# Edge aggregation of a graph network with every tile its own sum: 1632 tiles padded to 128 edges per row block in place of 1664 padded in pairs

## The chip, the cores and the metric

The kernel runs on one core of a Trainium2 chip, in one launch. The metric is the time of one execution on the device in microseconds (us), as the median of several runs; lower is better. The engines are named as the profile names them: PE is TensorE (PEld its weight loads), DVE is VectorE, ACT is ScalarE, POOL is GpSimd, SP is SyncE. A "q" behind an engine's name means its sequencer, which does the register work and hands the rest to the engine.

## The reference, cut to what matters

A network of two layers over 6250 nodes with 256 features. Each layer adds a graph attention over 200000 edges (`src`, `dst`), a mixing block and a feed-forward block to `x`. The change touches the graph attention alone. In both layers it has this form:

```python
score[e, h] = leaky_relu(own[src[e], h] + other[dst[e], h])      # 4 heads
w[e, h]     = exp(score[e, h] - bound[src[e], h])
out[n, h,:] = sum over edges e with src[e] == n of w[e, h] * feat[dst[e], h, :]
den[n, h]   = sum over the same edges of w[e, h]
```

In layer 0 a row of `feat` has 64 numbers that all four heads share (a table row of 68 with the four scores); in layer 1 it has 256 (a table row of 260). Four heads of 64 weighted features and four weights make the 260 columns that are summed in either layer.

## The kernel before, in words

**Blocks, tiles, pairs.** The nodes are cut into 49 row blocks of 128 (`NT`). `stage_sort` (L138) sorts the edges by source on the chip and pads the edges of each row block to a multiple of `UNIT`, which is 256 here. So two consecutive tiles of 128 edges, a pair, always belong to one row block. There are 1664 tiles and 832 pairs; `g.pair_block` holds the row block's number of every pair (one row of int32 on one partition). At the end of the sort PE counts, in two matmuls of 416 columns (L310), how many blocks end before each pair, and DVE turns the counts into the numbers (L454).

**One step.** `stage_aggregate` (L458) runs once in each layer: 208 steps of `KT` = 8 tiles, four steps to a turn, 52 turns. A step has these parts:

- POOL (L539): eight indirect DMAs, each gathering 128 table rows for one tile into `got`, a ring of four steps. The gather of a step waits until DVE has scaled the step four before it.
- SP (L554): the list of the tiles' rows, spread to all partitions (`spread`).
- DVE one_hot (L640) and one_hot_t (L649): the two 0/1 matrices of the step's eight tiles.
- PE score (L601): 24 small matmuls that fetch each edge's own score from its row block, ahead by two steps; it needs the block numbers.
- DVE exponents (L659 to L668), then ACT's exponential (L571, L574).
- DVE scale (L680): features times weights, 128 x 2048.
- PE sum (L614): for each tile the 0/1 matrix times the weighted rows, 128 x 260 f32; a call is two MATMUL instructions in the trace. The two tiles of a pair accumulate in one PSUM bank; the pairs take two banks in turn (`p % 2`), and a pair waits until DVE has added the one before the last.
- DVE add (L688): the pair's sum is added to `acc` at the columns of its row block. Each addition waits for the one before it and for PE.

**The order on each engine** is written out by hand. DVE, in step r: read four block numbers (L505); scale(r); add the second half of step r-1 (HIGH, two pairs); one_hot(r+1); one_hot_t(r+2); exponents(r+1); add the first half of step r (LOW, two pairs). PE: sum LOW of r; score(r+2), with a reading of four block numbers ahead of it; sum HIGH of r.
**The guest.** In layer 0 a second job, `BallMix` (L1103), shares the steps: one of 50 node tiles per turn. Its DVE parts stand at fixed places: `vector_first` after the HIGH additions (steps 0 and 3 of a turn), `vector_then` after the LOW additions (steps 3 and 0; the longest, a reciprocal of 3.35 us at L1305, in step 0). Its PE parts stand between score and sum HIGH. The last two turns have little or none of it; they are unrolled in Python, as the first two are.

The lines of the sum on PE and of the addition on DVE:

```python
for p in half:
    if not (first and r == 0 and p < 2):
        pe.wait_ge(added, i * KP + (p - 1))
    for k in (2 * p, 2 * p + 1):
        last = nc.tensor.matmul(ps_g[:, p % 2, 0:AW], hot[:, r % 2, k, :], weighted[:, r % 2, k, :],
                                start=(k == 2 * p), stop=(k == 2 * p + 1))
    last.then_inc(summed, 1)
```

```python
for p, b in zip(half, blocks):
    dve.wait_ge(summed, i * KP + p + 1)
    if not (first and r == 0 and p == 0):
        dve.wait_ge(added, i * KP + p)
    nc.vector.tensor_tensor(acc[:, ds(b * AW, AW)], acc[:, ds(b * AW, AW)], ps_g[:, p % 2, 0:AW], ALU.add).then_inc(added, 1)
```

## Time and profile before

| | |
|---|---|
| median of 3 runs | 7889.38 us (7887.55 to 7889.97) |
| profiled execution | 7881.56 us |
| its span, first to last instruction | 7879.9 us |
| mean granted PE clock | 0.808 of full |
| first gather of layer 0, last gather of layer 1 | 730.1 us, 6485.3 us |
| aggregation of layer 0, of layer 1 | about 730 to 2955 us, 4413 to 6527 us |

The span is 1.7 us less than the profiled execution's own time, and that is 7.8 us under the median. The two aggregations are the stretches in which POOL is busy with gathers. In the profile an engine's register instructions are not part of its busy time, so a reading of block numbers shows as idle time "issue" ahead of the instruction that follows it. A granted clock of 1.0 is 2.4 GHz, 0.5 is 1.2 GHz.

### The profile page before, as it was taken

What the parts mean: (1) busy time and instruction counts of PE and PEld (TensorE: products, weight loads), DVE (VectorE), ACT (ScalarE), POOL (GpSimd) and SP (SyncE); (2) the same over time, 40 slices, a digit from 0 to 9 for tenths busy, and PEclk for the clock granted to TensorE, in tenths of its full rate; (3) what the DMA queues carried; (4) which work ended last, traced back from release to release, by engine and by line L of the source; (5) the groups of instructions that cost most, each with busy time, mean ns of one, the idle gap of its engine ahead of it and who ended that gap; (6) DMA issues with size and microseconds to landing.
All of it is one profiled execution on the core that took longest, in us unless ns stands there. A gap on an engine that the chain in (4) does not pass through costs nothing. (4 is left out here: it accounts for less than half of the span.)

```text
span 7879.9 us, 120018 instructions
## 1 busy us (share of the span) xinstructions
PE 5711.8 (72%) x28170; PEld 4102.0 (52%) x28171; DVE 4394.6 (56%) x8623; ACT 1486.5 (19%) x4255; POOL 3530.4 (45%) x3902
## 2 busy tenths in 40 slices
PE   1128777777787873299279777777777764899998
PEld 1124666666666653166136555555555542666665
DVE  8955777777777766222452566666666657211111
ACT  4120222222222212022012100000000001233332
POOL 0002777777777750511511577777777770100000
PEclk8558888888888885699599877777777777699999
DMA  3020222222222251311210345444444461000000
GB/s 113 0 53 20 55 54 56 55 53 54 54 54 53 53 45 33 136 64 61 71 40 0 94 131 132 132 132 133 131 133 131 132 115 40 9 4 8 8 4 33
DMA packets 344680, 528.01 MB, mean 67 GB/s; under 512 B 106860, under 2 KB 197939, under 8 KB 344603
## 3 DMA queue, kind: packets, MB, share of 16 engines
q0 software_dynamic: 148480, 319.45, 18.5%
q1 hardware_dynamic: 196122, 207.67, 9.0%
q8 instruction: 32, 0.52, 0.0%
q14 instruction: 46, 0.37, 0.0%
HBM read 463.93 MB, written 62.89 MB: 67 GB/s over the span
## 5 line engine op out<-in xcount | busy, mean ns | idle before, releaser
L539 POOL DMA_INDIRECT got<-table,st_idx x3328 | 3183.4, 957 | 1291.0 <-issue 987.9
L614 PE MATMUL ps_sum<-weighted,hot 128*128 128x260 f32 x6656 | 2172.8, 486 | 362.1 <-DVE acc L688 356.7
L614 PEld LDWEIGHTS ps_sum<-weighted,hot 128*128 128x128 f32 x6656 | 1548.1, 244 | 852.0 <-DVE acc L688 512.8
L680 DVE TENSOR_TENSOR weighted<-got,ps_weight 128x2048 f32<-128x2048 f32 x416 | 951.8, 2288 | 803.1 <-issue 801.1
L601 PE MATMUL ps_score<-score_split,hot_t 128*128 x9984 | 686.4, 174 | 682.0 <-DVE z L668 655.9
L601 PEld LDWEIGHTS ps_score<-score_split,hot_t 128*128 128x128 bf16 x9984 | 546.6, 98 | 968.9 <-issue 860.1
L688 DVE TENSOR_TENSOR acc<-acc,ps_sum 128x260 f32 x1664 | 705.6, 424 | 276.5 <-DVE acc L688 145.3
L571 ACT ACTIVATE ps_weight<-z 128x32 f32<-128x32 f32 x416 | 83.6, 201 | 3174.2 <-DVE z L668 3174.2
L2769 DVE SCALAR_TENSOR_TENSOR x_res<-ps_yf,comb,x_res 128x256 f32 x392 | 189.8, 484 | 828.9 <-PE ps_yf L2685 701.6
L640 DVE TENSOR_TENSOR hot<-ps_score,row_loc 128x1024 f32<-128x1024 f32 x416 | 506.8, 1218 | 7.0
L2668 PE MATMUL ps_hf<-xt,ws_f 128*128 (+1 forms) x896 | 348.5, 542 | 19.3 <-DMA ws_f<-in_L_ffn_Wo_dram 19.3
L2685 PE MATMUL ps_yf<-ws_f,h2t 128*128 128x256 f32 x1568 | 347.7, 379 | 0.8 <-ACT h2t L2724 0.8
L2668 PE MATMUL ps_hf<-h1t,ws_f 128*128 128x448 f32 x896 | 346.0, 539 | 0.9 <-ACT h1t L2724 0.9
L2685 PEld LDWEIGHTS ps_yf<-ws_f,h2t 128*128 128x128 f32 x1568 | 298.2, 190 | 59.2 <-issue 20.2
L2668 PEld LDWEIGHTS ps_hf<-xt,ws_f 128*128 128x128 f32 x896 | 171.5, 192 | 187.3 <-issue 144.2
L2724 ACT ACTIVATE h2t<-ps_hf,own_scale 128x448 f32<-128x448 f32 x224 | 162.0, 723 | 508.3 <-PE ps_hf L2668 508.3
L2668 PEld LDWEIGHTS ps_hf<-h1t,ws_f 128*128 128x128 f32 x896 | 170.4, 190 | 149.9 <-issue 124.7
L1935 POOL DMA_DIRECT2D slots_out<-y_e x108 | 58.4, 541 | 400.9 <-DVE y_e L2018 400.9
L902 POOL PARTITION_ALL_REDUCE allmax<-colmax x1 | 0.5, 472 | 522.0 <-DVEq L1001 522.0
L1482 PE MATMUL ps_x<-ident,xs 128*128 128x128 f32 x400 | 111.1, 373 | 166.4 <-DVE xs L1513 162.8
L1491 PE MATMUL ps_r<-wl,st 128*128 128x8 f32 (+2 forms) x800 | 210.3, 381 | 6.1 <-DVE row L1534 0.7
L649 DVE TENSOR_SCALAR hot_t<-spread,lane 128x1024 bf16<-128x1024 bf16 x416 | 205.8, 495 | 12.8 <-DMA spread<-row_list 12.5
(430 smaller groups left out, 7015.5 us busy)
## 6 DMA issues: line engine op xcount, KB each, us to landing
spread<-row_list SPq DMA_DIRECT2D x416, 256.0 KB
got<-table,st_idx POOLq DMA_INDIRECT x3328
slots_in<-nought SPq DMA_DIRECT2D x1, 13824.0 KB
xin_e<-slots_in SPq DMA_DIRECT2D x108, 128.0 KB, 2.0
slots_out<-y_e POOLq DMA_DIRECT2D x108, 128.0 KB, 2.0
table<-row SPq DMA_DIRECT2D x50, 130.0 KB, 2.0
ball_rows<-xt SPq DMA_DIRECT2D x2, 3200.0 KB, 18.8
mix_xin<-ball_rows SPq DMA_DIRECT2D x50, 128.0 KB, 2.1
```

The lines of the kernel that those rows point to most:

```text
L539: pool.indirect_dma_start(got[:, r, k, :], None, table, bass.IndirectOffsetOnAxis(ap=st_idx[:, r, k:k + 1], axis=0))\
L601: last = nc.tensor.matmul(scores[:, k, :], hot_t[:, r % 2, k, :], split[:, :, :, :].rearrange("p t a c -> p (t a c)")[:, ds(b * (PARTS * S ...
L614: last = nc.tensor.matmul(ps_g[:, p % 2, 0:AW], hot[:, r % 2, k, :], weighted[:, r % 2, k, :], start=(k == 2 * p), stop=(k == 2 * p + 1))
L640: nc.vector.tensor_tensor(hot[:, r % 2, :, :], count_to.unsqueeze(1).to_broadcast([P, KT, P]), g.row_loc[:, ds(i * KT, KT)].unsqueeze(2).t ...
L649: nc.vector.tensor_scalar(hot_t[:, r % 2, :, :].rearrange("p k n -> p (k n)"), spread[:, r % SPREAD_RING, :], g.lane[:, 0:1], None, ALU.is ...
L680: nc.vector.tensor_tensor(out, v, w, ALU.mult).then_inc(scaled, 1)
L688: nc.vector.tensor_tensor(acc[:, ds(b * AW, AW)], acc[:, ds(b * AW, AW)], ps_g[:, p % 2, 0:AW], ALU.add).then_inc(added, 1)
L1491: last = nc.tensor.matmul(ps_r[:, r, 0:width], st[:, r, c, :], wl[:, c, :], start=(c == 0), stop=(c == 1))
L2668: last = nc.tensor.matmul(ps_h[:, j, 0:HW], ws[:, par, l, c, f * P:(f + 1) * P], rhs(c, hf), start=(c == 0), stop=(c == 1))
L2685: last = nc.tensor.matmul(ps_y[:, k % 4, 0:D], h2[:, c, k * P:(k + 1) * P], ws[:, par, 2, c, :], start=(c == 0), stop=(c == 1))
L2724: nc.scalar.activation(h[:, f, hf * HW:(hf + 1) * HW], ps_h[:, j, 0:HW], ACT.Relu, bias=own_s[:, par, 1, l, f:f + 1], scale=own_s[:, par, ...
L2769: nc.vector.scalar_tensor_tensor(xr, ps_y[:, k % 4, 0:D], comb[:, ds(t * 8 + pair * 2 + par, 1)], xr, ALU.mult, ALU.add).then_inc(y_used, 1)
```

## The change

Three things change together.

1. `UNIT` is 128: the edges of a row block are padded to a multiple of 128. There are then 1632 tiles, 204 steps, 51 turns. The sorted arrays keep their size of 1664 columns under a new name (`SORTED`).
2. A tile is a unit of its own: its own PSUM sum (start and stop on one call), its own addition to `acc`, its own block number. `g.pair_block` has 1632 numbers, and a step reads eight of them on PE and eight on DVE, LOW and HIGH are four units each. The counting at the end of the sort becomes four matmuls of 408 columns, in the PSUM tensor of the keys.
3. On DVE the reading of the block numbers stands behind `scale` in the program and no longer ahead of it.

With 51 turns only one turn follows the guest's 50 tiles; the loop runs from 2 to `TURNS - 1`, and the guest's last copy is made in the last turn.

```diff
-UNIT = 2 * P
-TILES = -(-((E + NT * (UNIT - 1)) // UNIT) * 2 // (STEP_RING * KT)) * STEP_RING * KT
-PAIRS = TILES // 2
+UNIT = P
+TILES = -(-((E + NT * (UNIT - 1)) // UNIT) // (STEP_RING * KT)) * STEP_RING * KT
+SORTED = -(-TILES // P) * P
...
-    g.pair_block = sbp("pair_block", [1, PAIRS], I32)
+    g.pair_block = sbp("pair_block", [1, TILES], I32)
...
-                for c in range(2):
-                    last = nc.tensor.matmul(ps_b[:, c, 0:PAIRS // 2], g.ones[0:NT, :],
-                                            past[:, c * (PAIRS // 2):(c + 1) * (PAIRS // 2)], start=True, stop=True)
+                pe.wait_ge(list_kept, len(LISTS))
+                for c in range(4):
+                    last = nc.tensor.matmul(ps[:, c, 0:TILES // 4], g.ones[0:NT, :],
+                                            past[:, c * (TILES // 4):(c + 1) * (TILES // 4)], start=True, stop=True)
...
-    KP = KT // 2
+    KP = KT
...
-                with eng.Fori(2, guest.TILES_) as turn:
-                    one_turn(turn, False, False)
-                for turn in range(guest.TILES_, TURNS - 1):
+                with eng.Fori(2, TURNS - 1) as turn:
                     one_turn(turn, False, False)
...
-                    b = blocks[k // 2]
+                    b = blocks[k]
...
-                    for k in (2 * p, 2 * p + 1):
-                        last = nc.tensor.matmul(ps_g[:, p % 2, 0:AW], hot[:, r % 2, k, :], weighted[:, r % 2, k, :],
-                                                start=(k == 2 * p), stop=(k == 2 * p + 1))
-                    last.then_inc(summed, 1)
+                    nc.tensor.matmul(ps_g[:, p % 2, 0:AW], hot[:, r % 2, p, :], weighted[:, r % 2, p, :],
+                                     start=True, stop=True).then_inc(summed, 1)
...
+                    scale(turn, r)
                     if first and r == 0:
                         blocks = (None,) * len(HIGH) + tuple(blocks_of(i * KP, len(LOW), DVE))
                     else:
                         blocks = blocks_of(i * KP - len(HIGH), KP, DVE)
-                    scale(turn, r)
...
                 if last:
+                    if guest is not None:
+                        guest.vector_first(dve, turn + 1, 0)
```

## Rows read from the trace of the kernel before

**Rows 1.** The page: busy tenths of DVE and POOL in 40 slices of the span

```profile
DVE  8955777777777766222452566666666657211111
...
POOL 0002777777777750511511577777777770100000
```

**Rows 2.** Layer 1, 4600 to 6200 us: groups by line (count, busy us, mean ns, idle before)

```profile
L539 POOL DMA_INDIRECT got<-table,st_idx x1274 | 1213.5, 953 | 388.0 <-issue 388.0
...
L680 DVE TENSOR_TENSOR weighted<-got,ps_weight 128x2048 f32<-128x2048 f32 x159 | 363.8, 2288 | 319.7 <-issue 319.7
L688 DVE TENSOR_TENSOR acc<-acc,ps_sum 128x260 f32 x636 | 269.5, 424 | 74.0 <-DVE acc L688 60.4 <-PE ps_sum L614 9.1
```

**Rows 3.** Layer 1, 4600 to 6200 us: waits (us in total, times, longest)

```profile
PE ps_score L601 <- DVE z L668: 296.0, 159, 4.1
DVE z L659 <- DMA got<-table,st_idx: 188.8, 157, 2.8
```

**Rows 4.** Layer 0, 1140 to 2740 us: groups by line

```profile
L539 POOL DMA_INDIRECT got<-table,st_idx x1207 | 1155.0, 957 | 445.1 <-issue 345.9 <-DVE weighted L680 88.3 <-ACT st_idx L566 11.0
...
L680 DVE TENSOR_TENSOR weighted<-got,ps_weight 128x2048 f32<-128x2048 f32 x151 | 345.5, 2288 | 284.0 <-issue 284.0
L688 DVE TENSOR_TENSOR acc<-acc,ps_sum 128x260 f32 x602 | 255.5, 424 | 127.9 <-PE ps_sum L614 65.5 <-DVE acc L688 48.8
```

**Rows 5.** Layer 1, DVE's timeline over one step (start, us, line, idle before)

```profile
4832.88 2.29 DVE L680 TENSOR_TENSOR weighted<-got,ps_weight 128x2048 f32<-128x2048 f32 x1 [1.91 <-issue]
4835.08 0.42 DVE L688 TENSOR_TENSOR acc<-acc,ps_sum 128x260 f32 x1
4835.71 0.43 DVE L688 TENSOR_TENSOR acc<-acc,ps_sum 128x260 f32 x1 [0.21 <-DVE acc L688]
...
4840.57 0.42 DVE L688 TENSOR_TENSOR acc<-acc,ps_sum 128x260 f32 x1 [0.22 <-DVE acc L688]
4842.90 2.29 DVE L680 TENSOR_TENSOR weighted<-got,ps_weight 128x2048 f32<-128x2048 f32 x1 [1.91 <-issue]
```

**Rows 6.** One reading of four numbers, L505 from 4840.5 to 4842.9 us (ns min/median/max)

```profile
L505 DVEq SEQ_ASSERT  x4: 23/23/23, 4841.9 to 4842.7; - x4
L505 DVEq TENSOR_LOAD <-pair_block x1: 962/962/962, 4840.7 to 4840.7; - x1
```

**Rows 7.** Loads of line L505 by count: two numbers on DVE, then all of DVE, of PE

```profile
L505 DVEq TENSOR_LOAD <-pair_block x1: 557/557/557, 747.4 to 747.4; - x1
...
L505 DVEq TENSOR_LOAD <-pair_block x418: 521/965/997, 747.4 to 6523.3; - x140
L505 PEldq TENSOR_LOAD <-pair_block x416: 327/332/343, 732.5 to 6494.6; - x139
```

**Rows 8.** A load of one number, in the expert stage at 3306.3 us, and DVE's timeline there

```profile
L1917 DVEq TENSOR_LOAD <-tile_expert x1: 302/302/302, 3306.3 to 3306.3; - x1
...
3306.31 0.69 DVE L2010 TENSOR_TENSOR h_e<-ps_he,b1s 128x512 f32<-128x512 f32 x1 [26.72 <-PE ps_he L1958]
```

**Rows 9.** PE's sums (L614) at the low clock, 4832.0 to 4833.0, and at the high clock, 4835.5 to 4837.0

```profile
L614 PE MATMUL ps_sum<-weighted,hot x3: 641/642/797, 4831.8 to 4832.8; 128*128 128x260 f32 x3
...
L614 PE MATMUL ps_sum<-weighted,hot x7: 382/383/487, 4835.6 to 4837.0; 128*128 128x260 f32 x7
```

**Rows 10.** Windows: engines' busy time, granted PE clock, DMA share, GB/s

```profile
1140.00:2740.00 1600.00, 1271.07 (x8032) 1024.36 (x8031) 1167.98 (x1952) 452.82 (x1544) 1154.95 (x1207) 0.86 0.27 54
4600.00:6200.00 1600.00, 1215.69 (x6365) 862.24 (x6365) 1000.17 (x1908) 73.65 (x477) 1212.33 (x1274) 0.75 0.49 132
```

**Rows 11.** Layer 0, DVE's timeline: an addition that waited for PE

```profile
1630.75 0.43 DVE L688 TENSOR_TENSOR acc<-acc,ps_sum 128x260 f32 x1 [0.45 <-PE ps_sum L614]
```

**Rows 12.** Layer 0, 730 to 2800 us: groups by line, two of the guest's on PE

```profile
L1183 PE MATMUL ps_mix<-bd,mix_ut 128*128 128x128 f32 x576 | 110.4, 345 | 0.0
...
L1209 PE MATMUL ps_mix<-ident,mix_o 128*128 128x128 f32 x188 | 38.0, 340 | 0.0
```

**Rows 13.** End of the sort, 446 to 460 us: groups by line

```profile
L310 PE MATMUL ps_pairs<-past,ones 49*128 49x416 f32 x4 | 3.1, 938 | 1.1 <-DVE past L452 1.1
...
L454 DVE TENSOR_SCALAR pair_block<-ps_pairs 1x832 int32<-1x832 f32 x1 | 1.0, 1014 | 3.2 <-PE ps_pairs L310 3.2
```

More of the change, by code:

```diff
@@ L131 @@
 LAST_KEY = KEY_BASE | ((64 * P - 1) << COL_BITS) | (NPAD - 1)
-GROUPS = TILES // P
+GROUPS = SORTED // P
 LISTS = ((0, 4), (4, 8), (8, 12), (12, 13))
 LOW_G = 8
-assert GROUPS * P == TILES and N <= 64 * P and NPAD <= 1 << COL_BITS and EJ + 2 * NT <= TILES
+assert GROUPS * P == SORTED and N <= 64 * P and NPAD <= 1 << COL_BITS and EJ + 2 * NT <= SORTED
 def stage_sort(nc, g, x, src, dst, ctx, slots_in):
@@ L144, in sbp @@
         return ctx.enter_context(nc.sbuf_tensor(name, shape, dt))
-    g.col_idx = sbp("col_idx", [P, TILES], I32)
-    g.row_loc = sbp("row_loc", [P, TILES])
-    g.pair_block = sbp("pair_block", [1, PAIRS], I32)
-    SPANS = ((0, LOW_G * P), (LOW_G * P, TILES))
+    g.col_idx = sbp("col_idx", [P, SORTED], I32)
+    g.row_loc = sbp("row_loc", [P, SORTED])
+    g.pair_block = sbp("pair_block", [1, TILES], I32)
+    SPANS = ((0, LOW_G * P), (LOW_G * P, SORTED))
     CHUNKS = (((0, 4), (4, 8)), ((8, 12), (12, 13)))
@@ L156, in negative @@
         b = k - 7
-        return ((n >> b) ^ ((TILES - 1) >> b if b >= 7 else 0)) & 1 == 1
+        return ((n >> b) ^ ((SORTED - 1) >> b if b >= 7 else 0)) & 1 == 1
     def sign_runs(k, lo, hi):
@@ L176, in stage_sort @@
         dsts = sb("dsts", [P, EJ], I32)
-        keys = [sb("keys_a", [P, TILES]), sb("keys_b", [P, TILES])]
+        keys = [sb("keys_a", [P, SORTED]), sb("keys_b", [P, SORTED])]
         junk = sb("below_sign", [P, 2, EJ], BF16)
@@ L193, in stage_sort @@
         end_col = sb("end_col", [NT, P])
-        pair_no = sb("pair_no", [NT, PAIRS])
-        past = sb("past", [NT, PAIRS])
+        pair_no = sb("pair_no", [NT, TILES])
+        past = sb("past", [NT, TILES])
         ps = own.enter_context(nc.psum_tensor("ps_keys", [P, 4, 512], F32))
@@ L200, in stage_sort @@
         ps_t = own.enter_context(nc.psum_tensor("ps_ends", [P, 512], F32))
-        ps_b = own.enter_context(nc.psum_tensor("ps_pairs", [P, 2, 512], F32))
         cleared, loaded, iotas, counted = sem("last_cleared"), sem("edges_loaded"), sem("sort_iotas"), sem("blocks_counted")
@@ L244, in _ @@
                 nc.gpsimd.iota(padded[:, :, :], pattern=[[1, NT], [0, 2]], base=0, channel_multiplier=0).then_inc(iotas, 1)
-                nc.gpsimd.iota(pair_no[:, :], pattern=[[1, PAIRS]], base=0, channel_multiplier=0,
+                nc.gpsimd.iota(pair_no[:, :], pattern=[[1, TILES]], base=0, channel_multiplier=0,
                                allow_small_or_imprecise_dtypes=True).then_inc(iotas, 1)
@@ L409, in _ @@
                 link(nc.vector.tensor_scalar(tot_i[:, :], cnt[:, :], float(UNIT - 1), None, ALU.add))
-                link(nc.vector.tensor_single_scalar(tot_i[:, :], tot_i[:, :], 8, ALU.logical_shift_right))
+                link(nc.vector.tensor_single_scalar(tot_i[:, :], tot_i[:, :], 7, ALU.logical_shift_right))
                 link(nc.vector.tensor_copy(npair[:, :], tot_i[:, :]))
@@ L414, in _ @@
                 real_keys(G4, EJ)
-                spare = keys[1][:, EJ:TILES].bitcast(I32)
+                spare = keys[1][:, EJ:SORTED].bitcast(I32)
                 link(nc.vector.memset(spare, LAST_KEY))
@@ L418, in _ @@
                                                pad_key[:, :, :].rearrange("p b two -> p (b two)")))
-                sign_keys(G4, TILES)
-                runs_of_128(G4, TILES)
+                sign_keys(G4, SORTED)
+                runs_of_128(G4, SORTED)
                 finish(1)
@@ L453, in _ @@
                 dve.wait_ge(blocks_of, 1)
-                nc.vector.tensor_scalar(g.pair_block[:, :].rearrange("a (c n) -> a c n", c=2),
-                                        ps_b[0:1, :, 0:PAIRS // 2], float(NT - 1), None, ALU.min)
+                nc.vector.tensor_scalar(g.pair_block[:, :].rearrange("a (c n) -> a c n", c=4),
+                                        ps[0:1, :, 0:TILES // 4], float(NT - 1), None, ALU.min)
 def stage_aggregate(nc, g, tag, table, width, shared, rows, row_list, acc, top, guest=None):
@@ L2785, in build_all @@
         g = Space()
-        g.row_list = nc.dram_tensor("row_list", [TILES // KT, KT * P], BF16).ap()
+        g.row_list = nc.dram_tensor("row_list", [SORTED // KT, KT * P], BF16).ap()
         stage_constants(nc, g, ctx)
```

## The prediction, made before the changed kernel was built or run

> **What bounds the kernel now.** I read the page's slices first, to find the stretches the change touches: POOL is busy in two blocks, slices 4 to 15 and 23 to 33, and DVE at about seven tenths there [rows 1]. These are the two aggregations, 208 steps each. The rest of the span is untouched but for a few instructions at the end of the sort.
>
> Then the groups by line in the steady part of each. Layer 1: 159 scalings in 1600 us, so a step takes 10.06 us [rows 2]. POOL issues 1274 gathers in that time, (1213.5 + 388.0) / 1274 = 1.26 us each, so eight make 10.06 us: POOL never rests, and it sets the step. The waits agree: DVE waits 188.8 / 159 = 1.19 us per step for gathered rows [rows 3]. DVE alone would need 10.06 - 1.19 = 8.87 us. Layer 0: 151 scalings in 1600 us, 10.60 us per step, and here POOL does wait for DVE's scaling, 88.3 us [rows 4]; no wait for gathered rows is in that view. DVE sets this step, with 127.9 / 151 = 0.85 us of idle time ahead of its additions.
>
> So layer 1 has 1.19 us of room on DVE per step, and layer 0 has none.
>
> **Part 1: fewer steps.** 204 steps in place of 208, twice. In layer 1 the four that go cost 10.06 us each. In layer 0 it is a turn without guest work, where POOL's 10 us is again the least a step takes. Gain: 40 us + 40 us. The work of a step that stays is the same on POOL, ACT and SP, and PE does the same 16 sum and 24 score instructions.
>
> **Part 2: four more additions per step on DVE.** An addition takes 0.424 us [rows 2, 4], but its place in the chain is longer: it waits for the one before, and two stand 4835.71 - 4835.08 = 0.63 us apart, the last two 0.64 [rows 5]. I take 0.64. Four more: +2.56 us per step. Nothing hides them, since DVE's program is in order. The lower end would be bare busy time, 4 x 0.424 = 1.70; I keep 0.64, since every second addition of a pair shows the 0.21 idle.
>
> **Part 3: reading eight numbers behind the scaling.** Before: DVE idles 1.91 us ("issue") between last addition and scaling [rows 5]. Inside it are one load of 0.96 us, begun while the last addition still ran, and four numbers checked at a pitch of (4842.7 - 4841.9) / 3 = 0.28 us [rows 6]. The change takes this off the path, and with it the 0.09 us by which an operation overlaps the one before: -2.00.
> After: the scaling starts, and its sequencer goes on to the reading. A load's time depends on how many numbers it fetches: one takes 0.30 [rows 8], the first one with two takes 0.557 and the least is 0.521, four take 0.965 [rows 7]. That is 0.22 us for each further number, so eight take 0.965 + 4 x 0.22 = 1.84. (The row does not hold a load of eight. The ends are 0.965, as four, and 1.93, two loads of four; I take 1.84, as three points lie on that line.) With 0.12 before the load, eight checks at 0.28 = 2.25, and 0.24 for the two waits and the address, the first HIGH addition starts 4.45 us after the scaling did; it starts 2.20 after it now, 4835.08 - 4832.88 [rows 5]. So the scaling covers only half of the reading: +2.25. Net of part 3: +0.25 us per step. Moving the reading gains nothing, as doubling it uses up the cover.
>
> **Part 4: one tile per PSUM bank.** A unit on PE is now two instructions, not four, with two banks still. Addition p+2 can't start before addition p has ended (0.43), the two signals have gone across (0.20 together, as the 0.21 idle of a chained addition [rows 5]) and PE has run the unit: about 0.71 at the high clock, an estimate from its two instructions, the second 0.383 long [rows 9]. That is 1.34 us for two additions, against 1.28 by their own pitch: +0.06 in each half of a step, +0.12. At the low clock a sum instruction takes 0.641 in place of 0.383 [rows 9] and the one ahead of it twice as long as before: the unit takes 1.28, the round 1.91, and each half loses 0.63, so 1.26 per step. The clock now: 0.75 in layer 1, so half of the time low; 0.86 in layer 0, so 0.28 low [rows 10]. With these shares: layer 1 +0.69, layer 0 0.72 x 0.12 + 0.28 x 1.26 = +0.44. That DVE does wait for PE between additions already is seen in layer 0, 0.45 us [rows 11].
>
> What stands behind that wait on PE: LOW is four units, of which the last two need DVE's additions of LOW, and these come after exponents(r+1). So score(r+2), which now starts as soon as z is there, moves about 1.5 us behind it, and HIGH and the guest's matmuls behind that. Counted from z: score 1.6 to 3.3; the guest 2.0 more in step 2 of a turn, half of 110.4 / 48 and 38.0 / 47 [rows 12], where DVE has no guest work to match it; unit 4 by 6.0 to 6.6. DVE's first HIGH addition is at 2.33 + 4.45 = 6.8. So the delay is hidden under DVE's reading; without that cover it would cost the 0.3 to 1.5 us by which PE is late. The next one_hot needs the score at 9.1: hidden. PE's own reading of eight numbers is some 1.2 us longer; PE waits 296.0 / 159 = 1.86 us for z at this place [rows 3], which covers it. POOL's gather waits for the scaling of four steps before: at steps over 10.06 it stands behind DVE.
>
> The guest's DVE parts are unchanged. Its loop instead of unrolled turns: nothing.
>
> **Part 5: the sort.** Four matmuls for two: four more instructions of at most 0.94 us on PE, overlapping, +2 to +4; DVE's L454 doubles, +1.0 [rows 13], and so does the comparison ahead of it, some +0.6. I take +4 us; the ends are 3 and 6.
>
> **The sum.** Layer 1: 8.87 + 2.56 + 0.25 + 0.69 = 12.37 us per step, now above POOL's 10.06. 204 x (12.37 - 10.06) - 40 = +431 us. Layer 0: 10.60 + 2.56 + 0.25 + 0.44 = 13.85. 204 x 3.25 - 40 = +623 us. With the sort +1058. The profiled execution took 7881.6 us; 8940. The median of the runs stands 7.8 above it, so I say 8945 us.
>
> **Rivals.**
> - *PE's clock stays low.* From the end of units 4 and 5 until the first HIGH additions are done PE has nothing to do, and again through one_hot and exponents. PE's work per step is spread thinner, over 12 to 14 us instead of 10. If PE never gets the high clock, each step pays 1.26 in part 4: 204 x (0.57 + 0.82) = +283, 9230 us. For it: in layer 1, with the longer waits of PE, the clock is already 0.75 against 0.86 [rows 10]. Against it: the work has no long pause either, as the four LOW units are now cut in two. The page "TensorE: Matmul & The Clock Gate" of the Trainium skill, section "HAM oscillation — how this bites in real kernels", says that a kernel whose matmuls come in short bursts between waits is throttled again at each wait and begins every burst cold; by it this rival is the outcome.
> - *The load doesn't grow with the count.* Eight numbers in 0.965: 408 x 0.88 = -359, 8590 us. Against it: two and four differ by 0.44 [rows 7]. For it: on PE four take 0.33.
> - *The reading is covered altogether.* If eight numbers were ready before the scaling ends, 2.20 us after its start, part 3 would be -2.00. Layer 1: 10.12 a step; layer 0: 11.60. 204 x 1.06 - 80 + 4 = +140, 8030 us. Against it: eight checks alone take 2.25.
> - *Faster than before.* The same cover, and DVE's additions at their bare 0.424 us with no wait between them: 4 x 0.424 - 2.00 = -0.30 per step in layer 0, and layer 1 back at POOL's pace. 204 x -0.30 - 80 + 4 = -137, 7750 us. The place is DVE's chain from the start of one scaling to the next; it decides where the four added additions cost less than the 2.00 us that leave the path, 0.50 us each, with the reading covered. The 0.21 us between additions of one pair [rows 5] speak against it.
> - *The load waits for the scaling.* If the move doesn't do what it says, and a load on DVE starts only when the scaling has ended, the reading begins 2.2 us later: 408 x 2.2 = +900, 9845 us. Against it: a load ended 0.3 us after the start of an operation of 0.69 us that it followed [rows 8].
>
> **How the numbers follow.** Forecast as summed 0.60 (its own range 8750 to 9150: clock shares from all high, 204 x (0.57 + 0.32) = -182, to half way to all low). Low clock 0.12, load of constant length 0.10, reading covered 0.08, load behind the scaling 0.07, faster 0.03. The range 8560 to 9290 takes in the first three, 0.82. About 0.2% is what a measurement of this kernel can tell from no change. Slower by more than that: 0.96; faster 0.03; within 0.01.
>
> **What the profile after would show.** Steps of about 12.4 us in layer 1 and 13.9 in layer 0 (from the count of L680 in 1600 us: 129 and 116). L680's idle "issue" near 0. DVE idle by "issue" of about 2.2 us ahead of the first HIGH addition. A load of 1.84 on DVE, 0.37 on PE. 3264 additions in place of 1664, 0.424 each, most with 0.21 or more of idle time before. No wait for gathered rows in layer 1; POOL waits for DVE's scaling in both. I am wrong if L680 keeps its idle time, if the load is not near 1.84, or if additions wait for PE by more than 0.3 us on average.

## The result, and the profile after

The changed kernel takes 10066.41 us, the median of 8 runs (10064.11 to 10069.43), against 7886.27 (7882.74 to 7889.97, 8 runs): 1.2765 times the time before, 95% interval 1.2751 to 1.2779. The prediction had the sign right and the size wrong: it said 8945 us, 1058 more than before in the profiled execution's terms. It became 2180 more.

The groups of the page of the kernel after whose busy time grew most (count, busy us, mean ns, idle before and its releaser):

```profile
L611 PE MATMUL ps_sum<-weighted,hot 128*128 128x260 f32 x6528 | 2700.3, 555 | 900.8 <-DVE acc L684 883.9
L684 DVE TENSOR_TENSOR acc<-acc,ps_sum 128x260 f32 x3264 | 1388.8, 425 | 2779.3 <-PE ps_sum L611 2581.1
...
L599 PE MATMUL ps_score<-score_split,hot_t 128*128 x9792 | 1280.6, 187 | 1003.8 <-issue 984.6
```

There are 3264 additions of 0.425 us, as forecast, but ahead of them DVE idles 2581 us for PE's sums, 6.3 us in each of the 408 steps. The 24 score matmuls of a step now occupy PE for 1280.6 / 408 = 3.14 us.

The steady part of each layer of the kernel after (the columns of [rows 10]):

```profile
1140.00:2740.00 1600.00, 1168.07 (x5021) 813.61 (x5022) 887.36 (x1591) 282.79 (x955) 712.57 (x748) 0.67 0.17 33
6600.00:8200.00 1600.00, 1113.13 (x4277) 679.61 (x4276) 849.22 (x1712) 49.57 (x321) 812.32 (x856) 0.62 0.33 89
```

No engine is near full: in layer 1 PE is busy 70% of the time, DVE 53%, POOL 51%, where POOL had 76% [rows 10]. The clock fell from 0.86 and 0.75 to 0.67 and 0.62. A chain across engines sets the step. The waits of layer 1 in this stretch name its links (us in total, times, longest):

```profile
DVE acc L684 <- PE ps_sum L611: 613.6, 588, 4.5
POOL got L537 <- DVE weighted L676: 507.9, 95, 8.7
PEld ps_sum L611 <- DVE acc L684: 503.3, 589, 2.8
...
PE ps_score L599 <- issue: 248.2, 107, 2.7
```

DVE waits for PE, PE's weight loads wait for DVE, and PE stands ahead of every score with no releaser in the profile. [Rows 3] had the score waiting for z and z for gathered rows; neither is in this view any more.

I cut each step of both traces at its landmarks on DVE and took means over the steps of these stretches (before: 151 in layer 0, 100 of layer 1; after: 94 and 107). The forecast's columns are its own terms added to those of before, with the rest of its step in the third row, in us:

```
                                   layer 0                    layer 1
                            before forecast after     before forecast after
scaling to 1st HIGH add      2.39    4.64    7.83      2.21    4.45    5.78
the additions, HIGH + LOW    2.30    5.30    5.21      2.13    5.38    6.04
all else of the step         5.94    3.91    4.02      5.71    2.54    3.11
step                        10.63   13.85   17.06     10.05   12.37   14.93
```

In layer 0 the whole miss is in the first row. In layer 1 that row misses by 1.33, the additions by 0.66, and "all else" by 0.57. From the first gather to the last, layer 0 takes 1228 us more and layer 1 takes 913; the other 41 are the steps still under way behind each last gather (40) and the sort: the first gather starts at 731.7 us in place of 730.1.

One step of layer 1 in the timeline of the kernel after (start, us, line, idle before):

```profile
7000.42 0.61 PEld L611 LDWEIGHTS ps_sum<-weighted,hot 128*128 128x128 f32 x2 [0.25 <-DVE acc L684]
7001.04 0.42 DVE L684 TENSOR_TENSOR acc<-acc,ps_sum 128x260 f32 x1 [0.68 <-PE ps_sum L611]
7002.27 0.42 DVE L684 TENSOR_TENSOR acc<-acc,ps_sum 128x260 f32 x1 [0.80 <-PE ps_sum L611]
7002.61 2.28 DVE L676 TENSOR_TENSOR weighted<-got,ps_weight 128x2048 f32<-128x2048 f32 x1
7003.76 3.06 PEld L599 LDWEIGHTS ps_score<-score_split,hot_t 128*128 128x128 bf16 x24 [2.73 <-issue]
7003.76 3.14 PE L599 MATMUL ps_score<-score_split,hot_t 128*128 x24 [2.00 <-issue]
...
7006.94 5.07 PE L611 MATMUL ps_sum<-weighted,hot 128*128 128x260 f32 x12
...
7008.32 0.42 DVE L684 TENSOR_TENSOR acc<-acc,ps_sum 128x260 f32 x1 [3.43 <-PE ps_sum L611]
```

and the instructions of the reading (L505) and of the score (L599) in it (ns min/median/max, first and last start):

```profile
L505 PEldq FUSED_REGOPS  x9: 46/146/151, 7000.4 to 7003.2; - x9
L505 PEldq SEQ_ASSERT  x8: 18/18/18, 7001.4 to 7003.4; - x8
...
L505 PEldq TENSOR_LOAD <-pair_block x1: 592/592/592, 7000.5 to 7000.5; - x1
L505 DVEq TENSOR_LOAD <-pair_block x1: 594/594/594, 7002.5 to 7002.5; - x1
```

```profile
L599 PEldq FUSED_REGOPS  x24: 46/46/51, 7003.7 to 7006.6; - x24
```

The scaling has no idle time ahead of it, as forecast. (The page has 133.6 us of it for the whole kernel, ahead of 48 of the 408 scalings; the section on DVE's branch comes back to it.) But read PE from the top. Its reading starts at 7000.42, in the same moment as the weight load of LOW's last unit, which had waited for DVE's second LOW addition. The reading takes until 7003.7, the score until 7006.9, and only then does PE start HIGH. DVE had its own eight numbers checked by 7005.4, three microseconds ahead of its first HIGH addition, as its load took 0.594 and not 1.84 us.

This is so in every step: in the 94 of layer 0 (1140 to 2740 us) and the 53 of layer 1 (6600 to 7400 us) PE's load of the numbers starts 0.00 to 0.13 us behind the start of that weight load. The cause, then, as I read it: **PE's sequencer stands at a weight load that waits**, so all register work behind it starts only at its release; that work (0.6 for the load, 8 times 0.28 for the checks) and a score paced by register work lie between DVE's LOW and HIGH additions. The rivals: the low clock, the doubled additions alone, DVE's own reading.

### The profile page after: what moved, and what is told of

Read it like the earlier page. It is cut to its first block and busy times, and to the rows that moved or that the text cites. A ratio compares the mean times of both kernels' runs of the same rounds, so it can differ in the third digit from the quotient of the medians.

```text
span 10062.2 us, 138552 instructions
## 1 busy us (share of the span) xinstructions
PE 7031.9 (70%) x27854; PEld 4622.8 (46%) x27855; DVE 5022.4 (50%) x10167; ACT 1484.4 (15%) x4231; POOL 3451.4 (34%) x3838
## 5 line engine op out<-in xcount | busy, mean ns | idle before, releaser
L537 POOL DMA_INDIRECT got<-table,st_idx x3264 | 3104.0, 951 | 3510.6 <-ACT st_idx L564 1473.7
L611 PE MATMUL ps_sum<-weighted,hot 128*128 128x260 f32 x6528 | 2700.3, 555 | 900.8 <-DVE acc L684 883.9
L684 DVE TENSOR_TENSOR acc<-acc,ps_sum 128x260 f32 x3264 | 1388.8, 425 | 2779.3 <-PE ps_sum L611 2581.1
L611 PEld LDWEIGHTS ps_sum<-weighted,hot 128*128 128x128 f32 x6528 | 1431.5, 259 | 2012.1 <-DVE acc L684 1862.8
L599 PE MATMUL ps_score<-score_split,hot_t 128*128 x9792 | 1280.6, 187 | 1003.8 <-issue 984.6
L599 PEld LDWEIGHTS ps_score<-score_split,hot_t 128*128 128x128 bf16 x9792 | 1018.1, 104 | 1458.3 <-issue 1229.9
L676 DVE TENSOR_TENSOR weighted<-got,ps_weight 128x2048 f32<-128x2048 f32 x408 | 930.5, 2281 | 134.4 <-issue 133.6
L1170 PE MATMUL ps_mix<-mix_xin,wq 128*128 128x128 f32 x1200 | 266.5, 420 | 2.1
L1170 PEld LDWEIGHTS ps_mix<-mix_xin,wq 128*128 128x128 f32 x1200 | 258.4, 330 | 4.8
L1231 ACT ACTIVATE mix_junk<-ps_mix 128x384 bf16<-128x384 f32 x200 | 101.8, 509 | 858.8 <-PE ps_mix L1181 442.5
```

Of the source, the lines that this page charges most:

```text
L537: pool.indirect_dma_start(got[:, r, k, :], None, table, bass.IndirectOffsetOnAxis(ap=st_idx[:, r, k:k + 1], axis=0))\
L599: last = nc.tensor.matmul(scores[:, k, :], hot_t[:, r % 2, k, :], split[:, :, :, :].rearrange("p t a c -> p (t a c)")[:, ds(b * (PARTS * S ...
L611: nc.tensor.matmul(ps_g[:, p % 2, 0:AW], hot[:, r % 2, p, :], weighted[:, r % 2, p, :], start=True, stop=True).then_inc(summed, 1)
L676: nc.vector.tensor_tensor(out, v, w, ALU.mult).then_inc(scaled, 1)
L1170: last = nc.tensor.matmul(bank[:, m * P:(m + 1) * P], self.mix.wq[:, c, (m0 + m) * P:(m0 + m + 1) * P], self.xin[:, c, :], start=(c == 0), ...
```

## The experiments

Times are medians of 4 executions, and differences are to the kernel of the same side (after 10066.4, before 7886.3). Ratios are to the kernel before as it ran beside each run, with 95% intervals; its median lay between 7875.5 and 7886.3 us there, so a difference of 10 us between two runs of different groups says nothing. A name that begins with b is the kernel before with one part of the change; one with a is the kernel after with one part taken back. The segments are those of the table above; lengths of a step are means over the middle of a layer, where the kernel after has 17.07 us in layer 0 and 14.96 in layer 1.

### What the parts cost alone

**b_own_sums**: sums and additions by tile, still with four numbers read and used twice.

```diff
+    KS = KT
-                    for k in (2 * p, 2 * p + 1):
...
+                    nc.tensor.matmul(ps_g[:, p % 2, 0:AW], hot[:, r % 2, p, :], weighted[:, r % 2, p, :],
+                                     start=True, stop=True).then_inc(summed, 1)
...
+                        blocks = twice(blocks_of(i * KP - TWO, KP, DVE))
```

> The kernel before with one thing of the change: each tile has its own PSUM sum and its own addition, four LOW and four HIGH units. Pairs, 1664 tiles, four numbers per reading, 12 score addresses per step and DVE's reading ahead of scale stay. Theory (PE's reading, now of four numbers, 1.7 us, and score stand behind two additions of their own step): a_pair_scores less the four further numbers, 9500 - 408 x 1.2 + 110 for the four steps more = about 9120 us. Rival (only the four additions on DVE count): 10.6 + 2.56 and 8.87 + 2.56 us per step, about 8700 us.

Measured 9063.28, ratio 1.1507 [1.1488, 1.1526], steps of 14.07 and 12.52. The additions take 4.94 us in layer 0 and 5.80 in layer 1. So this part is +1177 us, over half of the change.

**b_own_sums_read_first**: the same, with PE's reading at the top of the step, ahead of sum LOW.

```diff
+                        blocks = numbers(t, q)
+                    sum_up(turn, r, first, range(KS // 2))
+                    if exists(last, r, 2):
+                        score(t, q, first and r + 2 < STEP_RING, blocks)
```

> The run b_own_sums (9063 us) with PE's reading of four numbers at the top of the step. Theory (of its 1183 us over the kernel before, PE's held reading is one half, the four additions and their waits for PE the other): 1.2 us per step less, 416 x 1.2 = -500 us, about 8560 us; layer 1 at 11.3 us per step. Rival (the additions alone make the 1183 us): 9063 us.

Measured 8945.28, ratio 1.1345 [1.1326, 1.1364]. The expectation missed: only 118 us went, all in layer 0 (13.39; layer 1 12.63). The additions are now 5.17 and 5.90, with a reading of four numbers out of the way. So what stays is the price of the additions and of two banks: 2.87 and 3.77 us per step above before, where parts 2 and 4 of the prediction had 3.00 and 3.25. In layer 1 its low-clock price, 2.56 + 1.26 = 3.82, is the one that fits, at a granted clock of 0.59 (6200 to 7400 us).

**b_read_behind** and **a_read_ahead**: the third part alone, done and undone. The edit of b_read_behind, of which a_read_ahead's is the reverse:

```diff
+                    scale(turn, r)
                     if first and r == 0:
...
-                    scale(turn, r)
```

> The kernel before with part 3 alone: the reading of four block numbers stands behind scale on DVE. Theory (the reading runs on the sequencer while the scaling runs): 0.12 + 0.97 + 4 x 0.28 = 2.2 us, covered by the 2.2 us of the scaling, so DVE's step in layer 0 loses 1.7 to 2.0 us as far as PE keeps up, 208 x 1.7 = -350 us at most, -200 if PE is late; layer 1 stays at POOL's pace. About 7540 to 7690 us. Rival (a load waits for the running operation): no gain or up to 200 us slower.

> The changed kernel with part 3 undone: DVE reads its eight numbers ahead of scale. Theory (PE sets the step, DVE waits for it 3.4 us in layer 1 and 5 to 6 us in most steps of layer 0 ahead of the first HIGH addition, and the reading of 2.9 us goes into that wait): within 150 us of 10066. Rival (DVE sets the step): 408 x 2.9 = +1180 us, 11250 us.

b_read_behind: 7796.53, ratio 0.9896 [0.988, 0.9913], a gain of 90 us (84 against the kernel before that ran beside it), less than expected. Layer 0 falls to 10.15 us per step and stops there, as its groups by line show (1140 to 2740 us):

```profile
L539 POOL DMA_INDIRECT got<-table,st_idx x1261 | 1216.1, 964 | 384.3 <-issue 383.6 <-ACT st_idx L566 0.6
...
L688 DVE TENSOR_TENSOR acc<-acc,ps_sum 128x260 f32 x630 | 267.6, 425 | 337.3 <-PE ps_sum L614 278.0 <-DVE acc L688 42.8 <-issue 2.3
```

POOL rests no more: (1216.1 + 384.3) / 1261 = 1.27 us per gather, 10.15 for eight. Behind it DVE waits for PE, 278.0 us here and 65.5 in [rows 4]. **a_read_ahead**, part 3 undone in the changed kernel: 10165.62, ratio 1.2904 [1.2883, 1.2926], +99, layer 0 unchanged at 17.07. There DVE is early by more than a reading, so where it reads is worth nothing.

### PE's reading, and what it stands behind

**a_pe_read_first**: in the changed kernel the reading of the next score's numbers goes ahead of sum LOW (the edit above).

> The changed kernel with one move on PE: the eight block numbers for score(r+2) are read at the top of step r, ahead of the four LOW units, and no longer between the LOW units and score. Theory (PE's sequencer stands still at a weight load that waits for an addition, so its reading begins only after the fourth LOW unit and lies open between two pieces of PE work): the 2.9 us of reading move into PE's wait for the exponents, 408 x 2.9 = -1180 us, about 8880 us, and DVE's wait for PE ahead of the first HIGH addition falls from 3.4 to under 1 us in layer 1. Rival (DVE's additions and its own reading set the step, PE only fills its time): under 100 us gained, about 10000 us.

Measured 9182.68, ratio 1.1656 [1.1637, 1.1676]: -884 us, 300 short of expected. Scaling to first HIGH is 4.46 and 3.36 us, down from 7.83 and 5.78. The doubled additions are all still there, so they can't account for this part. The clock doesn't have layer 1's share of it, 204 times (14.96 - 13.12) = 375 us, as it is 0.59 there (6200 to 7400 us), lower than the 0.62 of the kernel after. In layer 0 it rose from 0.67 to 0.73, and a part of that layer's gain can be the clock's.

**a_split2**: LOW has two units, HIGH six, so that no weight load ahead of the reading needs an addition of the same half.

```diff
-                    sum_up(turn, r, first, range(KP // 2))
+                    sum_up(turn, r, first, range(2))
...
-            LOW, HIGH = range(KP // 2), range(KP // 2, KP)
+            LOW, HIGH = range(2), range(2, KP)
```

> The changed kernel with the step cut elsewhere: LOW is two units and HIGH is six, on PE and on DVE, so that no LOW unit waits for an addition of its own step. PE then reads its numbers while DVE makes the exponents, and score starts right behind z. Theory (the changed order, four units LOW, puts PE's reading and score behind DVE's additions): steps of about 12 us in layer 1 (from 15.0) and 13.5 to 14 in layer 0 (from 17.1), about 8780 us, more than reading first alone gave (9183). Rival (the reading costs PE its time wherever it stands, as its sequencer works in order): about 9180 us.

Measured 9375.57, ratio 1.1905 [1.1885, 1.1925]: -691 us, some 600 short. LOW's additions now take 1.06 and end early; but six HIGH units in two banks take 3.73 and 4.78 us, and DVE's load became long, as it now begins at `i * 8 - 6` (ns min/median/max):

```profile
L505 DVEq TENSOR_LOAD <-pair_block x410: 541/1845/1873, 748.4 to 8011.3; - x137
```

**a_four_banks**: four PSUM banks in layer 1 (layer 0 keeps two).

```diff
+    BANKS = 2 if shared else 4
...
-                        pe.wait_ge(added, i * KP + (p - 1))
+                        pe.wait_ge(added, i * KP + (p + 1 - BANKS))
```

> The changed kernel with four PSUM banks for the sums in layer 1 (two in layer 0, where the guest holds the others). A unit then waits for the addition four before it, so none of LOW waits for its own step. Theory (the two banks are the root: PE's sequencer is held at LOW's third unit until DVE has made the exponents and an addition, and reading and score come behind): layer 1 falls from 15.0 to about 11.2 us per step, 204 x 3.7 = -765 us, about 9300 us; layer 0 stays at 17.1. Rival (DVE's own chain is the bound in layer 1): under 150 us gained.

Measured 9459.5, ratio 1.1997 [1.1977, 1.2017]: -607, where 765 were expected. Layer 0 stays at 17.07 and layer 1 falls from 14.96 to 11.99: 2.31 in the time to the first HIGH addition (now 3.47) and 0.79 in the additions (now 5.25). Nothing was taken from the reading's length or the score's; only the weight loads ahead of them wait less.

**a_unchecked**: no checks of the numbers, in either reading.

```diff
-                                                                 min_val=0, max_val=NT - 1)
+                                                                 min_val=0, max_val=NT - 1,
+                                                                 skip_runtime_bounds_check_because="...")
```

> The changed kernel without the bounds check (SEQ_ASSERT) on the numbers that are read; they are cut to 0..48 where they are made. Eight instructions fewer per reading, 32 per turn on each of PE and DVE. Theory (PE's reading lies on the path, and DVE's loop in layer 1 is too long for its instruction store): reading shorter by 8 x 0.08 = 0.6 us on PE, 408 x 0.6 = -250 us, and the gap behind DVE's branch in layer 1 falls to 0.27 us, -130 us: about 9690 us. Rival (the loop's length doesn't matter for the gap): gap 2.8 us stays, about 9820 us.

Measured 9026.92, ratio 1.145 [1.1431, 1.1469]: -1039, far more than expected. I had taken only the SEQ_ASSERT for the check. With it goes the register work beside it, as line L505 from 6998 to 7012 us shows:

```profile
L505 PEldq FUSED_REGOPS  x1: 46/46/46, 7001.3 to 7001.3; - x1
L505 PEldq TENSOR_LOAD <-pair_block x1: 593/593/593, 7001.4 to 7001.4; - x1
L505 DVEq FUSED_REGOPS  x1: 57/57/57, 7002.3 to 7002.3; - x1
L505 DVEq TENSOR_LOAD <-pair_block x1: 596/596/596, 7002.4 to 7002.4; - x1
```

A reading is now its load alone. The score starts 2.39 - 1.3 = 1.1 us behind the release in place of 3.34. The steps are 14.51 and 12.40. DVE's pause behind its branch in layer 1, the subject of a section below, went too, as this expectation had it: its loop has 210 instructions here, and the pause is 0.27 us. So some of layer 1's gain isn't the reading's; a_moved_48 below prices the pause at 53 us.

**a_four_banks_unchecked**: both.

> Both of the above. Theory: layer 0 as a_unchecked, layer 1 DVE-bound near 10.4 us per step, about 9020 us. Rival (with PE out of the way the shorter reading brings nothing more): a_four_banks less 120 us.

Measured 8599.3, ratio 1.0908 [1.089, 1.0926]. Layer 1 is at 10.17, near POOL's pace, with all eight additions in it and a granted clock of 0.68 (5300 to 7100 us), lower than the 0.75 of before; layer 0, with two banks, is at 14.51. So with the chain cut layer 1 costs almost nothing more than before, low clock and doubled additions included. The time came out 421 us under the one expected, nearly all in layer 0, which was to lose 0.6 us per step and lost 2.56, as in a_unchecked. On top of a_unchecked the four banks bring 428 us, by themselves 607.

### The score's register work

**a_pair_scores**: the score of an odd tile is fetched at its even neighbour's address; the reading of eight numbers stays.

```diff
-                    b = blocks[k]
+                    b = blocks[k // 2 * 2]
```

> The changed kernel, but score takes the row block of the even tile for both tiles of two (so edges at a block's border get another row's score: this part of the computation is changed). All eight numbers are still read. Theory (the 24 score matmuls are paced by PE's sequencer, which now works out 24 addresses per step and not 12): the score's span falls from 3.1 to 1.7 us, on PE's path, 408 x 1.45 = -590 us, about 9475 us. Rival (the score matmuls are slow since PE is at its low clock): they stay at 3.1 us and nothing changes, 10066 us.

Measured 9499.85, ratio 1.2056 [1.2036, 1.2076]: -566. The same 24 matmuls need 12 address computations, and pass in half the time (line L599, 7000 to 7013 us):

```profile
L599 PE MATMUL ps_score<-score_split,hot_t x24: 172/180/192, 7009.7 to 7011.2; 128*128 x24
L599 PEldq FUSED_REGOPS  x12: 46/46/51, 7009.6 to 7011.1; - x12
```

1.7 us from first to last end in place of 3.14. The clock of layer 1 is 0.61 here, so it is not the clock that slowed the score. **a_split2_pair_scores** joins it to a_split2.

> The run a_split2 with the score of a_pair_scores on top (odd tiles take the row block of the even tile: that part of the computation is changed). Theory: score 3.1 to 1.7 us; the two are separate costs on PE's path, but now DVE's reading and its additions are close behind, so it brings less than the 566 us that it brought alone: 150 to 400 us below a_split2. Rival (DVE sets the step of a_split2): under 50 us.

Measured 9208.33, ratio 1.1689 [1.167, 1.1709], 167 under a_split2: all in layer 0 (13.65 from 14.51; layer 1 14.10 from 14.05). My reading of layer 1 is that DVE's load of 1.845 us sets the first HIGH addition there, so that a shorter score is worth nothing; the next section shortens that load.

### What sets the length of a load

**b_aligned**: the kernel before, with a second list of the numbers shifted by two, so that DVE's four stand at a multiple of four.

```diff
+    g.pair_shift = sbp("pair_shift", [1, PAIRS + 4], I32)
...
-                        blocks = blocks_of(i * KP - len(HIGH), KP, DVE)
+                        blocks = blocks_of(i * KP - len(HIGH) + 2, KP, DVE, g.pair_shift)
```

> The kernel before with a second copy of the pairs' numbers, two places further on, from which DVE reads: its four numbers then begin at a multiple of four (16 bytes), as PE's do, and no longer in the middle. Theory (a load of four numbers at a multiple of four is one access; in the middle it is several, which is why DVE's load takes 0.965 us and PE's 0.33): DVE's load falls to about 0.34, and layer 0 gains 208 x 0.62 = 130 us, less what PE is late, 7750 to 7800 us. Rival (a load on DVE costs 0.22 us for each further number): 0.965 and 7880 us stay.

Measured 7802.07, ratio 0.9904 [0.9887, 0.992]. The load of four (ns min/median/max):

```profile
L508 DVEq TENSOR_LOAD <-pair_shift x414: 339/344/365, 753.6 to 6440.2; - x138
```

0.344 in place of 0.965 [rows 7], for the same four numbers. The time falls by 84 us (73 against the kernel before that ran beside it), less than the 130 of the load alone: layer 0's step is at 10.19, near POOL's pace. **a_split2_aligned** does this to a_split2, with a shift of six.

> The run a_split2 with a second list of numbers, from which DVE reads at multiples of eight. In a_split2 DVE's load of eight took 1.845 us, in the changed kernel 0.598: there the reading begins 6 numbers ahead of a multiple of eight, here 4. Theory (a load is quick where it begins at a multiple of four numbers): 0.6 us again, and as DVE's first HIGH addition waits for the reading in part of the steps, 100 to 500 us less than 9376, about 9100 us. Rival (the load's length comes from what runs beside it in the other order): 1.845 us and 9376 us stay.

Measured 9293.26, ratio 1.1793 [1.1774, 1.1813]: -82 against a_split2, under the 100 to 500 expected. The load is 0.598 again; layer 1's step falls from 14.05 to 13.65 and layer 0's stays at 14.51, so there DVE's load didn't set the first HIGH addition. **b_behind_aligned** joins b_aligned and b_read_behind.

> The kernel before with the reading behind scale and with the aligned list. Each alone brought layer 0 to 10.15 and 10.18 us per step, and the gathers allow no less than 10.04. Theory (both remove the same room, POOL sets the step): at most 208 x 0.1 = 20 us below either, 7775 to 7800 us. Rival (the two add up, 75 + 84 us): 7725 us.

Measured 7796.92, ratio 0.9896 [0.9879, 0.9912], the same as b_read_behind: POOL sets both layers' steps, 10.15 and 10.03, so nothing further on DVE can help. These two are the fastest versions here, ahead of both kernels, by 1% of the kernel before.

### DVE's pause behind its branch

In layer 1 of the kernel after, DVE's sequencer pauses 2.84 us behind the branch that ends each turn. The line of the branch, first of the kernel after (7030 to 7034.5 us), then of the run a_moved_48 below (7010 to 7016 us):

```profile
L520 DVEq COMPARE_BRANCH  x1: 63/63/63, 7030.9 to 7030.9; - x1
L520 DVEq FUSED_REGOPS  x1: 74/74/74, 7033.7 to 7033.7; - x1
```

```profile
L520 DVEq COMPARE_BRANCH  x1: 56/56/56, 7012.5 to 7012.5; - x1
L520 DVEq FUSED_REGOPS  x1: 74/74/74, 7012.8 to 7012.8; - x1
```

In layer 0, and before, the pause is 0.27. A turn of layer 1's loop has 274 DVE instructions in the trace, before it had 170; layer 0's has 279 and no such pause. **a_shifted** and **a_split2_aligned_shifted** were to move the loop by 96 empty instructions.

> The changed kernel with 96 empty instructions on DVE's queue once, ahead of layer 1's loop: nothing but the place of the loop in DVE's program moves. Theory (DVE's loop in layer 1 lies so that its instructions are fetched again in every turn: 2.8 us stand behind its branch there against 0.27 in layer 0, and 1 us somewhat later): the gap falls to 0.27 us, and layer 1 gains 51 x 2.5 = 130 us, about 9935 us. Rival (the gap belongs to the loop's content, whatever its place): 10066 us, gap 2.8 us.

> The run a_split2_aligned with the 96 empty instructions as well. In a_split2 the gap behind DVE's branch in layer 1 was 4.4 us. Theory (place of the loop): 0.3 us there, 51 x 4 = 200 us less than a_split2_aligned, about 8900 us. Rival: same as a_split2_aligned.

10060.86 (ratio 1.2768 [1.2747, 1.2789]) and 9291.93 (1.1793 [1.1773, 1.1813]): no change. I first took this for the fall of the idea that the place matters. It was none: the trace of a_shifted has the same 36944 DVE instructions as the one without, so the empty instructions were never in the program. The two runs after it use waits that are already met:

```diff
             dve.wait_ge(cleared, 2)
+            if TOPPED:
+                for _ in range(96):
+                    dve.wait_ge(cleared, 2)
```

Two of them make one instruction, so 96 are 48 (and 512 are 256).

> 48 already satisfied waits (each an instruction of its own) stand ahead of layer 1's loop on DVE, so that the loop's 274 instructions begin 48 further on; the loop itself is unchanged. Theory of place: DVE's sequencer holds its program in blocks, and layer 1's loop lies across the edge of one block more than it can hold. Then the loop fits after the shift: the gap behind the branch falls from 2.84 us to about 0.27, the instruction fetches from 289 to about 50, and the time by 51 x 3.1 = 160 us at most, 130 to 160, to about 9920. Theory of length or content: nothing changes, gap 2.8 to 2.9, 10066 within 20 us. The waits themselves cost about 48 x 0.02 = 1 us. The earlier shift by 96 empty instructions was none: its trace has as many DVE instructions as the one without them, 36944.

> The same with 256 satisfied waits. Theory of place with blocks of 256 instructions: a shift by one whole block leaves the loop where it was against the edges, so gap 2.8 us, about 290 fetches, 10066 plus 5 us for the waits, while the shift by 48 removes them. Theory of place with another size of block: gap gone here too, about 9920. Theory of length or content: both runs unchanged.

a_moved_48: 10013.76, ratio 1.2701 [1.268, 1.2722]. a_moved_256: 10099.88, ratio 1.2809 [1.2788, 1.2831]. The pause is 0.29 us in the first and 2.82 in the second, and the DMA queue of instruction fetches (packets, MB, share) says the same, first of a_moved_48:

```profile
q14 instruction: 48, 0.39, 0.0%
```

and of a_moved_256:

```profile
q14 instruction: 290, 2.38, 0.1%
```

The loop's place decides, since its length and content are the same in all three and a shift of 48 ends the pause; that a shift of 256 leaves it is what blocks of 256 instructions, or of a number that divides 256, would give. If they are of 256, a loop of 274 lies in two of them or, from 17 of the 256 starting places, in three, and then fetches again in each turn: (289 - 46) packets over some 49 turns are 5 a turn, with 289 on the page of the kernel after and 46 on that of before. The page "Runtime: NRT & Kernel Launch" of the Trainium skill, section "Instruction fetch mechanics", says that an engine holds two blocks of 256 instructions and that a taken branch to outside them stalls for a fetch; the two runs agree. That a_moved_256 is 33 us slower than the kernel after is mostly its waits, 256 from 5647.1 to 5672.9 us.

The gain was smaller than expected, 53 us and not 130 to 160. The 0.63 us per step that went ahead of the scaling came back, 0.57 of it, as a later first HIGH addition (6.35, was 5.78): DVE gets there sooner and waits for PE.

## Why the prediction was wrong

**Direction, and what bounds the kernel now**: right. POOL did set layer 1 and DVE layer 0; b_read_behind stops at POOL's pace.

**Part 1**: the steps went, 1632 gathers per layer. But "PE does the same 16 sum and 24 score instructions", true as it is, counted only what the engine runs. The sequencer computes an address for each tile and part, 24 per step and not 12, and this sets the score's 3.14 us in place of 1.7. a_pair_scores: 566 us.

**Part 2**: right. 3264 additions of 0.425, and b_own_sums_read_first shows 2.87 and 3.77 us for parts 2 and 4 together.

**Part 3**: the sign of the first half was right: no idle time ahead of the scaling. The load of eight was mis-sized. I drew a line through one, two and four numbers on DVE, and set aside PE's load of four in 0.332 [rows 7]. That row held the answer: PE's numbers begin at a multiple of four, DVE's at two past it. At a multiple of four, four take 0.34 and eight 0.60; at two past, 0.965 and 1.845. So 1.84 was right for a place the changed kernel does not use. This error alone would have made the forecast too long, by 408 times 1.24 = 506 us, near the rival with a constant load; it hid part of the other miss.

**Part 4** holds the step that failed. "PE's own reading of eight numbers is some 1.2 us longer", and PE's wait of 1.86 us for z "at this place" is what "covers it": this took a cover from the kernel before. There no weight load ahead of the score waited for an addition of its half. With one tile to a bank the third and fourth LOW unit do; I had seen that they stood behind DVE's additions, and let the score slip by 1.5 us for it, but not the reading. The reading now begins where z has long been there, so all its 3.3 us lie open (its length: 0.59 + 8 times 0.28 and the address, not 1.2 more than a hidden one). "So the delay is hidden under DVE's reading" failed with it, the more so as DVE's reading was short. In layer 0 the guest's matmuls, 3.36 us per step (1168.07 - 558.0 - 294.4 of PE's busy time, over 94), stand in the same gap; hence 7.83 there and 5.78 in layer 1. The runs, beside the 1121 us by which the forecast was short: a_pe_read_first -884, a_unchecked -1039, a_four_banks -607 from layer 1 alone. They shorten one chain at different links, so they can't simply be added.

**The clock.** The rival's premise came true: 0.67 and 0.62, where I had kept 0.86 and 0.75. The page "TensorE: Matmul & The Clock Gate" of the Trainium skill, section "HAM oscillation — how this bites in real kernels", says that matmuls in short bursts between waits lose the clock; here it fell, though not to 0.5 throughout. Its price I can bound only in part. In layer 1 the additions took 0.66 us more than forecast, 204 times 0.66 = 135 us; in layer 0 they took no more. But work of PE ahead of the first HIGH addition is slower too, and the forecast had no term for it, as it saw DVE's reading there. A unit takes 1.38 us (7006.94 to 7008.32) where I had 0.71 at the high clock; in layer 0 its median is 1.23, and the guest's matmuls take 3.36 us per step where they took 2.39 before, (1271.07 - 668.3 - 242.1) / 151. As an estimate from above that is 0.67 us per step in layer 1 and 0.52 + 0.97 = 1.49 in layer 0, 441 us in all. No run held the clock fixed, so this share isn't shown. What is shown is that a low clock alone doesn't make layer 1's step long: a_four_banks_unchecked has 10.17 us at 0.68. In layer 0 the clock rose with each shortening of the chain (0.67, then 0.72 to 0.77 in a_pair_scores, a_pe_read_first, a_unchecked and a_split2), so there it goes with the chain; in layer 1 of a_pe_read_first it did not rise.

**Part 5**: I said 4 us, and the first gather starts 1.6 us later. In the runs with the same sort it starts anywhere from 730.5 (a_split2) to 735.4 us (a_four_banks), so this can't tell 2 from 4.

**DVE's loop**: "Its loop instead of unrolled turns: nothing" looked at the guest alone. That a longer body can cost a fetch on every turn was in no part: a pause of 2.84 us per turn, worth 53 us net.

**What would show**: of the three signs that I named for being wrong two came, the load far from 1.84 and additions that wait for PE, 2581 / 3264 = 0.79 us on average. The third did not: the scaling lost its idle time, but for the 48 steps behind the branch.

What stays open: why a_pe_read_first and a_split2 fell short by 300 and 600 us is accounted for by their segments (additions in two banks at the low clock, the long load, the pause), but I did not test each remainder by itself. The two halves of the PE chain were never both removed in layer 0, and the clock's share of the miss was not separated.

## What to carry to other kernels

When a change adds a wait on an in-order engine, list what its sequencer does behind that wait, register loads, checks and addresses too: cover that they had before is not theirs any more. Finer units double more than the visible operations; here the addresses, the checks and the round trips through two banks. Read a register load's length by where its numbers begin before extrapolating by their count, and look at the branch of a loop that grew past 256 instructions.

## What the runs showed of the hardware that I had not expected

- A load of registers from SBUF is priced by its starting place: four numbers 0.34 us or 0.965, eight 0.60 or 1.845, at a multiple of four and at two past it.
- Register work of PE behind a weight load that waits for a semaphore starts only at the release: 7000.42 for both, and within 0.13 us of each other in 147 steps of the kernel after.
- A checked number costs 0.28 us on PE and DVE, and without the check nothing: the reading of eight fell to its load, 0.59.
- Small matmuls with an address of their own each pass at one per 0.13 us (3.14 / 24), with an address for every two at 0.07.
- DVE's loop of 274 instructions costs 2.84 us at its branch, 5 packets of instruction fetches in a turn, in one place, and 0.29 when it begins 48 instructions further on; 256 further on the pause is back. A loop of 279 in layer 0 has none.
